# A mixture-of-experts kernel: the last stage's first six tiles loaded during the last expert pairs

### Which function is being tuned?

```python
def reference(x, ctx_2048, g_xattn, g_ffn, gate_w, w_gate, w_up, w_down):
    x = x + tanh(g_xattn[0]) * mha_causal(_layernorm(x), ctx_2048, ctx_2048)   # x: 64 x 64 x 256, 16 heads
    x = x + tanh(g_ffn[0]) * moe(_layernorm(x), gate_w, w_gate, w_up, w_down)
    return x

def moe(hidden_states, gate_w, w_gate, w_up, w_down):      # 32 experts, INTER 96, TOP_K 8
    x = hidden_states.reshape(-1, H)                        # T = 4096 rows of H = 256
    probs = jax.nn.softmax(x @ gate_w, axis=-1)
    w, sel = jax.lax.top_k(probs, K)
    w = w / jnp.sum(w, axis=-1, keepdims=True)
    ...
    g = jnp.einsum('ech,ehi->eci', xg, w_gate)              # xg: the rows of each expert, capacity 2048
    u = jnp.einsum('ech,ehi->eci', xg, w_up)
    y = jnp.einsum('eci,eih->ech', jax.nn.silu(g) * u, w_down).reshape(E * C, H)
    out = jnp.zeros((T + 1, H), x.dtype).at[t_slot].add(w_slot[:, None] * y)
    return out[:T].reshape(B, S, H)
```

### What was edited?

A TensorE product over the experts' tile counts gives two sums: the tiles of experts 0 to 29, and those of all 32. Since a token's eight experts are in ascending order, its ranks 0 to 5 can only belong to experts 0 to 29. Each sum is turned into a pair count, half of the sum rounded up, plus six (the ring of `yb`: when the copy for pair q is done, the scatter of pair q - 6 has landed). SyncE waits until VectorE's count of copied pairs (`y_done`) has reached the first number and loads ranks 0 to 5 of the first six tiles, then the second number, and loads ranks 6 and 7 of them. ScalarE adds six further increments to `y_done` after the last pair, each behind the landing of one buffer's last scatter, by a small copy. The buffers `yl` become six instead of four. TensorE and VectorE now enter the last stage without waiting for the last scatters.

```diff
--- before.py
+++ after.py
@@ -45,6 +45,8 @@
     PER_WORD = 4
     WORDS = NL // PER_WORD
     PAD_ID = T * TOP_K
+    RY = 6
+    SOON = 6
     Q = HD ** -0.5
     WPIECE = 4
     NWP = E // WPIECE
@@ -81,6 +83,7 @@
         word_list = sbuf(persist, "word_list", [1, WORDS], I32)
         alive = sbuf(persist, "alive", [P, NL], F32)
         pad_to = sbuf(persist, "pad_to", [P, NL], F32)
+        ready_at = sbuf(persist, "ready_at", [1, 2], I32)
 
         LOADS = ((0, 2), (2, 8), (8, 16), (16, 24), (24, 32))
         x_in = [sem(f"x_in{i}") for i in range(len(LOADS))]
@@ -91,7 +94,7 @@
             "ident_set", "parity_set", "allowed_set", "warm_set"))
         tanh_done, yfac_done = sem("tanh_done"), sem("yfac_done")
         weights_split = sem("weights_split")
-        lists_made = sem("lists_made")
+        lists_made, ready_step = sem("lists_made"), sem("ready_step")
 
         with ExitStack() as phase:
             RINGC = 4
@@ -200,6 +203,7 @@
             wmax_ps = turn[:, 1, 0:3]
             n_ps = r_ps[0:E, 0:1]
             s0_ps = r_ps[0:E, 1:2]
+            ready_ps = r_ps[0:1, 2:4]
             rows_ps = o_ps[0:1, 0:NL]
             left_ps = s_ps[:, 0, 0:NL]
             exps_ps = pT_ps[0:1, :, :].rearrange("p c n -> p (c n)")[:, 0:NL]
@@ -498,6 +502,7 @@
                         last = nc.tensor.matmul(n_ps, cum_run[:, t, :], onesb[:, 0:1], start=(t == 0), stop=(t == 1))
                     last.then_inc(n_done, 1)
                     pe.wait_ge(list_step, 6)
+                    nc.tensor.matmul(ready_ps, cb[:, :], tri[0:E, E - TOP_K + SOON:E + 1:TOP_K - SOON], start=True, stop=True)
                     nc.tensor.matmul(s0_ps, tri[0:E, 0:E], cb[:, :], start=True, stop=True).then_inc(s0_done, 1)
                     pe.wait_ge(list_step, 14)
                     nc.tensor.matmul(rows_ps, scale128[:, :], lb, start=True, stop=False)
@@ -923,6 +928,7 @@
                     nc.vector.tensor_copy(cb[:, :], cf[:, :]).then_inc(list_step, 1)
                     dve.wait_ge(s0_done, 1)
                     nc.vector.tensor_copy(sf[:, :], s0_ps).then_inc(list_step, 1)
+                    nc.vector.tensor_scalar(ready_at[:, :], ready_ps, float(2 * RY + 1), None, ALU.add).then_inc(ready_step, 1)
                     dve.wait_ge(list_step, 7)
                     nc.vector.tensor_scalar(la, list_at[:, :], sf[:, 0:1], None, ALU.subtract).then_inc(list_step, 1)
                     dve.wait_ge(list_step, 8)
@@ -946,6 +952,9 @@
                     nc.vector.scalar_tensor_tensor(pad_to[:, :], left_ps, part_id[:, 0:1], iota_pad[:, :], ALU.is_le, ALU.mult
                                                    ).then_inc(lists_made, 1)
                     dve.wait_ge(list_step, 15)
+                    dve.wait_ge(ready_step, 1)
+                    nc.vector.tensor_scalar(ready_at[:, :], ready_at[:, :], 1, None, ALU.logical_shift_right
+                                            ).then_inc(lists_made, 1)
                     two = le[:, :].rearrange("p (q t) -> p q t", t=2)
                     nc.vector.scalar_tensor_tensor(lp[:, :], two[:, :, 1], float(E), two[:, :, 0], ALU.mult, ALU.add
                                                    ).then_inc(list_step, 1)
@@ -1026,7 +1035,7 @@
                         scatter(j)
 
         with ExitStack() as phase:
-            RX, RY, RI, RC = 6, 6, 12, 4
+            RX, RI, RC = 6, 12, 6
             xt = sbuf(phase, "xt", [P, RX, 2, ROW], U16)
             xt16 = xt[:, :, :, :].bitcast(F16)
             xt32 = xt[:, :, :, :].bitcast(F32)
@@ -1038,6 +1047,7 @@
             yb = [sbuf(phase, f"yb{i}", [P, 2, D], F32) for i in range(RY)]
             ids = [sbuf(phase, f"ids{i}", [P, 2], I32) for i in range(RI)]
             yl = [sbuf(phase, f"yl{i}", [P, TOP_K, D], F32) for i in range(RC)]
+            landed = sbuf(phase, "landed", [P, RY], F32)
             yv = sbuf(phase, "yv", [P, 2, D], F32)
             ident32 = sbuf(phase, "ident32", [P, P], F32)
             ysum = sbuf(phase, "ysum", [P, D], F32)
@@ -1072,12 +1082,15 @@
                         for t in range(2 if q >= RX else 1):
                             row = nc.sync.value_load(row_list[0:1, 2 * q + t:2 * q + t + 1], min_val=0, max_val=E * EROWS - P)
                             sp.dma_start(xt[:, b, t, :], xg[bass.ds(row, P), :]).then_inc(xt_in[b], 16)
-                    for b in range(RY):
-                        sp.wait_ge(yb_out[b], 32 * (PAIRS // RY))
-                    for t in range(NT):
-                        if t >= RC:
-                            sp.wait_ge(sum_step, 2 * (t - RC) + 1)
-                            sp.wait_ge(half_made, t - RC + 1)
+                    for i, ranks in enumerate((slice(0, SOON), slice(SOON, TOP_K))):
+                        ready = nc.sync.value_load(ready_at[0:1, i:i + 1], min_val=RY, max_val=PAIRS + RY)
+                        sp.wait_ge(y_done, ready)
+                        for t in range(RC):
+                            sp.dma_start(yl[t][:, ranks, :], ytab_all[t * P * TOP_K:(t + 1) * P * TOP_K, :].rearrange(
+                                "(p r) d -> p r d", r=TOP_K)[:, ranks, :]).then_inc(yl_in[t], 16)
+                    for t in range(RC, NT):
+                        sp.wait_ge(sum_step, 2 * (t - RC) + 1)
+                        sp.wait_ge(half_made, t - RC + 1)
                         sp.dma_start(yl[t % RC][:, :, :], ytab_all[t * P * TOP_K:(t + 1) * P * TOP_K, :].rearrange(
                             "(p r) d -> p r d", r=TOP_K)).then_inc(yl_in[t % RC], 16)
 
@@ -1143,7 +1156,7 @@
                     pe.wait_ge(ident_copied, 1)
                     pe.wait_ge(y_done, PAIRS)
                     for t in range(NT):
-                        pe.wait_ge(yl_in[t % RC], 16 * (t // RC + 1))
+                        pe.wait_ge(yl_in[t % RC], 16 * (t // RC + 2))
                         wait(pe, half_read, t - 1)
                         for r in range(4):
                             last = nc.tensor.matmul(y_ps[t % 2][:, 0, :], ident32[:, :], yl[t % RC][:, r, :],
@@ -1191,6 +1204,11 @@
                         if 0 <= q - 1 < PAIRS:
                             hidden_turned(q - 1)
 
+                    act.wait_ge(y_done, PAIRS)
+                    assert PAIRS % RY == 0
+                    for b in range(RY):
+                        act.wait_ge(yb_out[b], 32 * (PAIRS // RY))
+                        nc.scalar.activation(landed[:, b:b + 1], yfac[:, 0:1], ACT.Copy).then_inc(y_done, 1)
                     for t in range(NT):
                         act.wait_ge(fin_done, t + 1)
                         act.dma_start(out_rows[t * P:(t + 1) * P, :], xs[:, t, :]).then_inc(stored, 16)
@@ -1252,7 +1270,7 @@
 
                     for t in range(NT):
                         b = t % RC
-                        dve.wait_ge(yl_in[b], 16 * (t // RC + 1))
+                        dve.wait_ge(yl_in[b], 16 * (t // RC + 2))
                         wait(dve, fin_done, t)
                         nc.vector.tensor_tensor(yv[:, :, :], yl[b][:, 4:6, :], yl[b][:, 6:8, :], ALU.add).then_inc(sum_step, 1)
                         dve.wait_ge(sum_step, 2 * t + 1)
```

### What does the profiler show before the change?

The page is one execution under the profiler, slowest core; times in us unless marked ns, Lnnn a source line. Parts: engine busy times, 40 slices in busy tenths (PEclk is TensorE's granted clock), DMA queues, the critical chain, the costliest instruction groups (busy, mean ns, idle before and its releaser), DMA issues.

```text
span 893.4 us, 27012 instructions
## 1 busy us (share of the span) xinstructions
PE 686.0 (77%) x7390; PEld 547.4 (61%) x7390; DVE 710.2 (79%) x2212; ACT 568.2 (64%) x1469; POOL 544.5 (61%) x586
## 2 busy tenths in 40 slices
PE   3876777786777724208999999999999999937776
PEld 2655666665666623006778787887877787725554
DVE  7777899999999848755888888888888888827776
ACT  5878987887788835355777777777777777710000
POOL 3067747777777767862777777677777777740000
PEclk9998555555555555557999999999999999969999
DMA  9645658876563376875777777777777777649997
GB/s 226 188 163 183 201 172 242 266 234 225 194 219 138 123 225 196 223 214 169 215 221 224 219 216 229 219 225 225 222 227 216 216 228 225 187 191 412 421 422 311
DMA packets 137741, 202.62 MB, mean 227 GB/s; under 512 B 50560, under 2 KB 114048, under 8 KB 133504
## 3 DMA queue, kind: packets, MB, share of 16 engines
q1 hardware_dynamic: 106016, 118.15, 45.0%
q0 software_dynamic: 26112, 77.63, 23.5%
q10 hardware_dynamic: 5472, 5.13, 1.7%
HBM read 114.07 MB, written 86.77 MB: 225 GB/s over the span
## 4 chain that ended last, share of the span: by engine, by line
PE 40%; DMA 8%; issue 3%; DVE 2%; POOL 1%; ACTq 1%; ACT 0%; DVEq 0%; SPq 0%; POOLq 0%
PE gu_ps L1102 18%; PE y_ps L1123 9%; DMA yl<-ytab 8%; PE xT_ps L1091 7%; PE hT_ps L1113 3%; PE y_ps L1149 2%; POOL ytab L1275 1%; ACTq L1181 0%; ACT hb L1171 0%; DVE yb L1237 0%; DVE hf L1222 0%; ACTq L1182 0%; DMA ytab<-yb,ids 0%; DVE yv L1257 0%; DVE xT L1204 0%
## 5 line engine op out<-in xcount | busy, mean ns | idle before, releaser
L1275 POOL DMA_INDIRECT ytab<-yb,ids x288 | 278.0, 965 | 116.5 <-issue 86.2
L1021 POOL DMA_INDIRECT xg<-xrow,slots x256 | 257.9, 1007 | 129.6 <-issue 72.5
L1102 PE MATMUL gu_ps<-wgu,xT 128*128 x1728 | 192.7, 249 | 9.6 <-issue 2.0
L1102 PEld LDWEIGHTS gu_ps<-wgu,xT 128*128 128x128 f16 x1728 | 129.1, 97 | 70.1 <-issue 47.8
L556 ACT ACTIVATE pr<-sc,nmax 128x64 f32<-128x64 f32 x512 | 125.3, 338 | 0.9 <-DVE nmax L695 0.9
L1123 PE MATMUL y_ps<-wdn,hT 96*128 x864 | 118.1, 272 | 0.1
L1091 PE MATMUL xT_ps<-identh,xt 128*128 128x128 f16 x1152 | 89.1, 221 | 35.2 <-DMA xt<-xg 35.2
L1171 ACT ACTIVATE hb<-hf,wfac 128x192 f16<-128x192 f32 x144 | 65.5, 455 | 70.0 <-DVE hf L1222 70.0
L1222 DVE SCALAR_TENSOR_TENSOR hf<-gu_ps,xt,sg 128x96 f32<-128x96 f32 x288 | 83.3, 314 | 21.3 <-issue 20.7
L1237 DVE COPY yb<-y_ps 128x512 f32<-128x512 f32 x144 | 98.5, 684 | 0.8 <-PE y_ps L1123 0.8
L1091 PEld LDWEIGHTS xT_ps<-identh,xt 128*128 128x128 f16 x1152 | 75.3, 99 | 36.1 <-DMA xt<-xg 36.1
(11 more groups left out here) (181 smaller groups left out, 1073.9 us busy)
## 6 DMA issues: line engine op xcount, KB each, us to landing
xt<-xg SPq DMA_DIRECT2D x282, 152.0 KB
yl<-ytab SPq DMA_DIRECT2D x32, 1024.0 KB, 9.1
cdup<-in_ctx_dram SPq DMA_DIRECT2D x64, 128.0 KB, 3.6
stage<-in_L_ffn_w_gate_dram SPq DMA_DIRECT2D x16, 384.0 KB, 5.3
stage<-in_L_ffn_w_up_dram SPq DMA_DIRECT2D x16, 384.0 KB, 4.4
stage<-in_L_ffn_w_down_dram SPq DMA_DIRECT2D x16, 384.0 KB, 4.9
xg<-zrow SPq DMA_DIRECT2D x32, 152.0 KB
ytab<-yb,ids POOLq DMA_INDIRECT x288
```

What stands on the lines that cost most here:

```text
L1021: nc.gpsimd.indirect_dma_start(xg, bass.IndirectOffsetOnAxis(ap=slots[b][:, j % 2, c:c + 1], axis=0), xrow[:, j % XR, :], None).then_inc(s ...
L1102: last = nc.tensor.matmul(gu_ps[b][:, t * GU:(t + 1) * GU], xT[b][:, t, src + half, :], wgu[:, part, half, bass.ds(at, GU)], start=(i == 0 ...
L1275: nc.gpsimd.indirect_dma_start(ytab_all, bass.IndirectOffsetOnAxis(ap=ids[q % RI][:, t:t + 1], axis=0), yb[r][:, t, :], None).then_inc(yb_ ...
```

### How long did it take before?

| quantity | value |
|---|---|
| median of 3 runs | 895.27 us (893.53 to 895.71) |
| profiled execution, own time | 895.25 us |
| its span | 893.4 us |
| PE, DVE, ACT, POOL busy | 77%, 79%, 64%, 61% |
| DMA moved | 202.62 MB, mean 227 GB/s |
| chain that ended last | PE 40%, DMA 8% (yl<-ytab) |
| DMA in the last four of 40 slices | 412, 422, 421, 311 GB/s |

### Faster or slower?

Faster: a run takes 1.6% less time than it did.

The changed kernel took 880.29 us (median of 4 runs, 878.83 to 882.26) against 894.40 us beside it (median of 4, 890.81 to 895.71): ratio 0.9844, interval 0.9822 to 0.9866. By this ratio it is 14.0 us faster, with 12.0 to 15.9 us as its bounds. The profiled execution took 880.42 us, its span is 878.6 us.

The account below looks back on a forecast made before the run. DMA was taken as the bound where the change acts. Gains of 16.8 us (six tiles) and 3 us (earlier start), less 2 us (low clock) and 0.5 us (added steps), net -17.3 us: 895.3 to 878 us, range 871 to 885.

Parts of the forecast that it names:

- The main cause, the use of idle DMA time: End of pairs into last stage: six tiles of loads, 6.3 MB, move into the idle gap before the DMA-bound stage.
- The second release at 142 of 144 pairs: Loads of ranks 6 and 7: released near 786 us, from some 272 filled tiles; their 1.6 MB takes 4 us more.
- Six tiles worth 6 x 2.80 = 16.8 us: Last stage: 26 bound tiles instead of 32, each 2.80 us for load and store, gain 16.8 us.
- A start 3 us earlier: Start of last stage: tile 0 whole near 790, its buffer reloaded near 793, 3 us before the old first load.
- The low clock: First tiles' matmuls in the last stage: first refills come slowly at the low clock, costing 2 us.
- The added steps: The added count, its two vector steps and the six copies: an estimated cost of 0.5 us.
- Crowding as the way to a slower end: Last pairs: 6 KB reads crowd the last scatters, the result-buffer ring stalls the pairs, 899 us; chance of slower 0.03.

### Why was the prediction right, and which terms were not?

The forecast was 878 us (871 to 885), 17.3 us faster than before; 880.3 us was measured, 14.0 us faster.

- **The main cause, the use of idle DMA time: right.** The last stage is bound by the DMA queues (421 GB/s, a share of 1.02, where 1 is full), while they stood at a share of 0.3 during the last pairs and the wait for the last scatter. The change starts 6.3 MB of loads there. Between 770 and 805 us the mean rate rose from 187 to 341 GB/s, 5.4 MB that the last stage no longer has to move and that take 12.8 us at 421 GB/s (the mean share rose from 0.51 to 0.92). With the same six buffers and the same split loads, but all loads issued after the last scatter, the kernel took 893.84 us, the same as the kernel before beside it (ratio 0.9996, 0.9979 to 1.0012): the early start is the whole gain.
- **The second release at 142 of 144 pairs: right.** It was worked out from an estimated 272 filled tiles; the trace shows the loads of ranks 6 and 7 issued at 784.08, right behind the 142nd copy. With these loads held back until every scatter had landed, the kernel took 885.4 us: the last quarter of the bytes decides when the first tile is whole.
- **Six tiles worth 6 x 2.80 = 16.8 us: too much.** A period of the stage, 2.80 us, moves a load and a store. The early tiles' loads leave the stage, their stores do not. The load alone is 1.05 MB / 421 GB/s = 2.49 us, 14.9 us for six. The runs agree: from the first reload to the end it took 82.7 us with 26 tiles left and 87.7 us with 28 (four tiles early), 2.5 us a tile.
- **A start 3 us earlier: wrong.** The first tile was forecast whole near 790 and its buffer reloaded near 793, with the old first load at 795.95. Measured were 791.96 and 795.90, no earlier at all, and by the end of the pairs (786.26 in this trace, 788.23 in the other) 1.9 us later. The forecast gave the early loads 314 GB/s from 772 on, 421 less the 107 GB/s that the pairs moved from 775 to 780. But in the kernel before, the last gather of rows was issued by 771.95, and the queues stood at a share of 0.82 up to 774, at 0.27 only after that; from 770 to 775 they moved 237 GB/s. The changed kernel moved 266 GB/s in all up to 775, at a share of 0.97, and 352 GB/s up to 780, at 0.90; it reached 419 only after that. So the ranks 6 and 7 of the first tile, issued at 784.08, stood behind the other loads and took 7.9 us to land, not 4. SyncE also took 5.5 us to issue the first six loads (770.62 to 776.1, up to 1.77 us for one), but by the shares the queues were idle for only 0.65 us of those ten. How much the slow issues and how much the gathers' traffic held the rate down was not isolated. Then the first tile's sums on TensorE took 3.8 us, not the 3 us between 790 and 793, and the reload itself had to arrive. From 794 to 798 the queues idled 2.5 us.
- **The low clock: right as a cost, and it sat on the first reload.** The forecast put 2 us on slow first refills. TensorE had stood idle for 6.5 us when the first tile came, and its granted clock was 0.50, the 1.2 GHz level. With 64 transposes put into that gap the clock was 1.00, the 2.4 GHz level, the first reload came 2.1 us after the first sums had begun instead of 3.8, and the end came 1.8 us earlier after the last copy (90.6 us, not 92.3), by the traces of one execution each; the medians, 878.85 and 880.29 us, are too close to show it. The Trainium skill states in "TensorE: Matmul & The Clock Gate", section "Loop structure matters more than you think", that a matmul behind a long wait for a DMA runs cold; this trace agrees.
- **The added steps, an estimated 0.5 us: not resolved.** With all loads issued late and every added step kept, the interval reaches from 1.9 us faster to 1.1 us slower than the kernel before.
- **Crowding as the way to a slower end: it happened, but off the path.** The last scatter was known to have landed 10.4 us after the last copy of a pair's result, against 7.6 us with all loads late. No pair was held up by it: VectorE, which waits for a buffer's scatter before each copy into it, shows no such wait between 765 us and the last copy, and that copy ended at 786.3 us, ahead of the 786.7 to 788.2 us of the other five traces.

The terms in a row, by the two traces, from the last copy to the end (105.2 to 92.3 us): 26 tiles instead of 32 make the stretch from first load or reload to the end 14.75 us shorter (97.45 to 82.70, six loads of 2.49 us), 2.05 less than forecast. The forecast's 3 us of earlier start and 2 us of low clock made 1 us of gain; in their place stands a first reload 1.9 us later, 1.8 us of it the low clock. That leaves 12.8 us. The profiled executions' spans differ by 14.8 us, 2.0 us more, because the pairs ended 2.0 us earlier in one of them. These ends vary from 786.3 to 788.2 us over six traces, with early loads (786.3, 786.7, 787.4, 788.2) as without (787.6, 788.2); one trace of each kernel cannot tell whether any of that belongs to the change. So a part of how near the 878 us came may be luck: two terms were too large by 5 us together.

What stays open: how much more than six buffers would give, which was not run, and what held the queues to 266 GB/s at the start of the early loads.

### What carries over to other kernels?

Where a stage is bound by transfers, look for the stretch before it in which the queues idle, and count what can be started there in bytes, not in periods of the stage: only what leaves the stage counts, and stores that stay are still paid. The number of buffers loaded early matters less than when the first of them is whole, since its reload is what restarts the queue; with four instead of six the kernel took 881.8 instead of 880.3 us, and the runs of the two overlap. A release by a count worked out from the data (here pairs, rounded up, plus the depth of the ring) is worth having even for the last quarter of the bytes: with these held back, 8.4 of some 14 us of gain were left.

### What did the runs show of the hardware?

- The loads of one engine's queue slowed the scatters of another's: with all the early reads in flight, the last of the small copies of ScalarE that follow the landings began 10.4 us after the last copy of a pair's result; with no early reads it was 7.6 us, and with ranks 6 and 7 held back, so that the queues stood at a share of 0.28 from 790 to 795 us, 7.5 us. The Trainium skill states in "DMA: Bandwidth & Descriptors", section "Issuing engines are not separate DMA queues", that transfers run on the same 16 engines and interleave, whichever engine started them; these traces agree.
- A busy share is not a rate: the queues moved 266 GB/s at a share of 0.97 (770 to 775 us, gathers, scatters and first early loads) and 421 GB/s at 1.02 (the last stage).
- Issuing a load took SyncE from 0.32 to 1.77 us. The tile view of the changed kernel (count, ns min/median/max, first and last start), then the second six early loads alone, then the twelve with all loads late:
```profile
L1094 SPq DMA_DIRECT2D yl<-ytab x26: 319/320/320, 795.9 to 858.2; - x26
L1089 SPq DMA_DIRECT2D yl<-ytab x12: 320/472/1769, 770.6 to 786.5; - x12
```
```profile
L1089 SPq DMA_DIRECT2D yl<-ytab x6: 320/454/496, 784.1 to 786.5; - x6
```
```profile
L1088 SPq DMA_DIRECT2D yl<-ytab x12: 336/454/553, 795.4 to 800.9; - x12
```
Whole tiles of 1 MB took 0.32 us each with the queues full. Split loads took 0.45 us in the median and 0.55 us at the most when all of them were issued after the pairs, and 0.50 us at the most for the second six of the changed kernel, with the queues full and scatters of the pairs still running. Only among the first six, right behind the gathers, did one take 1.77 us, and the six took 5.5 us. So neither full queues nor running scatters slow an issue by themselves; what does was not isolated.
